# Indices on a second DMA queue, dense parts made compactly, and a reordered first stage, in an embedding interaction tower

**Profiler page.** How to read it: one execution, slowest core, us unless ns; L and a number is a source line. 1 busy time by engine, 2 the same in 40 slices (tenths; PEclk the granted TensorE clock), 3 DMA queues, 4 the chain that set the end, 5 groups by cost and what they waited for, 6 DMA issues and landing times. The chain is left out here.

```text
span 228.0 us, 4605 instructions
## 1 busy us (share of the span) xinstructions
PE 196.0 (86%) x1940; PEld 138.1 (61%) x1940; DVE 151.8 (67%) x158; ACT 58.0 (25%) x145; POOL 157.6 (69%) x164
## 2 busy tenths in 40 slices
PE   0009799999676999899899979989999999998995
PEld 0006366595242586387377448648787979796873
DVE  3439999999969839819918933982718365472630
ACT  2210355055310132131041122213231323232322
POOL 3777777777877777777777777777777777775000
PEclk9999999999997999999999999999999999999999
DMA  5999999979590289998999969918954940000000
GB/s 156 242 318 404 241 416 388 218 191 324 144 262 7 52 182 325 365 225 295 331 198 398 240 142 352 220 16 218 346 125 170 322 83 10 9 9 9 0 3 0
DMA packets 36490, 45.38 MB, mean 199 GB/s; under 512 B 26635, under 2 KB 29942, under 8 KB 33142
## 3 DMA queue, kind: packets, MB, share of 16 engines
q1 hardware_dynamic: 31328, 43.76, 62.8%
q0 software_dynamic: 5120, 1.32, 5.3%
q10 hardware_dynamic: 22, 0.01, 0.0%
HBM read 39.80 MB, written 5.28 MB: 198 GB/s over the span
## 5 line engine op out<-in xcount | busy, mean ns | idle before, releaser
L319 POOL DMA_INDIRECT e_nat<-in_tbl_dram,ids x160 | 157.4, 984 | 51.3 <-issue 48.4
L502 DVE TENSOR_TENSOR prod<-x_odd,bank 128x1024 f32<-128x1024 f32 (+1 forms) x30 | 45.4, 1570 | 32.8 <-issue 26.1
L502 DVE TENSOR_TENSOR prod<-x_even,bank 128x2048 f32<-128x2048 f32 (+1 forms) x25 | 44.7, 1854 | 24.4 <-issue 21.9
L601 PE MATMUL bank<-prod,c_all 128*32 128x128 f32 (+1 forms) x880 | 47.3, 331 | 6.2 <-DVE prod L502 6.2
L529 PE MATMUL bank<-late,small_parts 125*64 125x512 bf16 x216 | 36.1, 402 | 18.2 <-DVE late L479 17.7
L529 PEld LDWEIGHTS bank<-late,small_parts 125*64 125x64 bf16 x216 | 20.0, 113 | 33.0 <-issue 18.0
L479 DVE TENSOR_SCALAR late<-x_odd,const 125x2048 bf16<-125x2048 f16 x54 | 36.3, 743 | 2.9 <-DMA x_odd<-idx 2.9
L601 PEld LDWEIGHTS bank<-prod,c_all 128*32 128x32 f32 x880 | 24.7, 110 | 20.4 <-DVE prod L502 10.9
L628 PE MATMUL bank<-z,late 128*128 128x128 f32 (+1 forms) x176 | 32.3, 328 | 0.0
L639 PE MATMUL bank<-h,late 128*128 128x128 f32 (+1 forms) x176 | 30.4, 325 | 0.1
L639 PEld LDWEIGHTS bank<-h,late 128*128 128x128 f32 x176 | 26.1, 191 | 2.7 <-ACT h L401 0.3
(11 more groups left out here) (46 smaller groups left out, 116.8 us busy)
## 6 DMA issues: line engine op xcount, KB each, us to landing
x_even<-x_by_f SPq DMA_DIRECT2D x12, 1024.0 KB, 12.2
x_odd<-x_by_f SPq DMA_DIRECT2D x12, 1024.0 KB, 9.7
x_by_f<-x_t SPq DMA_DIRECT2D x32, 160.0 KB, 4.6
x_nat<-in_r_x_dram SPq DMA_DIRECT2D x8, 624.0 KB, 5.3
x_odd<-idx SPq DMA_DIRECT2D x6, 512.0 KB, 7.4
e_nat<-in_tbl_dram,ids POOLq DMA_INDIRECT x160, 2.8
prod<-n_dense_and_weights_dram SPq DMA_DIRECT2D x1, 1536.0 KB, 8.3
prod<-in_sel_a_dram SPq DMA_DIRECT2D x1, 1280.0 KB, 11.8
```

The source lines that it names most:

```text
L319: nc.gpsimd.indirect_dma_start(e_nat[:, g, n * D:(n + 1) * D], None, T[f"tbl_{t}"], bass.IndirectOffsetOnAxis(ap=ids[:, g, t:t + 1], axis= ...
L502: nc.vector.tensor_tensor(piece[n % NPR][:, 0:HALF_H * wd].rearrange("p (h n) -> p h n", n=wd), x, e, ALU.mult).then_inc(prod_ready, 1)
L601: ins = nc.tensor.matmul(zp[32 * q:32 * q + 32, half * W:half * W + wd], c_all[:, k, pair, :], piece[n % NPR][:, pair * wd:(pair + 1) * wd ...
```

**Starting point.**

| what | us |
|---|---|
| median of 3 runs | 230.67 |
| profiled execution, its own time | 229.84 |
| its span in the trace | 228.0 |
| TensorE busy, matmul | 196.0 |
| VectorE busy | 151.8 |
| ScalarE busy | 58.0 |
| GpSimd busy, nearly all of it gathers | 157.6 |
| first one-hot tile starts on VectorE | 15.66 |
| first product of unit 0 starts on VectorE | 64.84 |
| TensorE's wait for gathers at the transpose of unit 4 (136.50) | 1.04 |

**Reference program.**

```python
e = jnp.stack([tbl_0[ids[:, 0]], ..., tbl_15[ids[:, 15]]], axis=1)      # [2048, 16, 16]
A = jnp.repeat(r_x0, 16, axis=1)                                        # r_x0 is [2048, 39, 16]
Bm = jnp.repeat(e, 39, axis=2).reshape(b, 16 * 39, 16)
z = jnp.einsum('bnh,bnd,nk,khd,kd->bkh', A, Bm, alpha, w, hv[..., 0])
h = jnp.concatenate([z.reshape(b, -1), dense_ctx], axis=1)              # 256 + 16
h = jnp.maximum(h @ W_top1 + b_top1, 0.0)                               # 512
h = jnp.maximum(h @ W_top2 + b_top2, 0.0)                               # 256
return h @ W_top3
```

**Modification.** The indices of the small tables are loaded first, on ScalarE's DMA queue, which also stores their f16 copy and broadcasts the first two. SyncE now begins with the ids that the gathers use. The first load of x comes behind the indices; the two transposes of x move to after one-hot tiles 8 and 42 (from before the first and after 12). The third part of the small tables is made behind the first one-hot tile. The dense features and weights are loaded as 80 x 512 once, split into three parts there, stored to DRAM as bf16 and spread into `dense_parts` by 17 small DMAs. In unit 0 the transpose of the gathered rows comes four lookups ahead of the end, and its spreading waits for one copied bank of the last lookup at a time. The order of the gathers and of the last units is as it was.

```diff
-            sp.dma_start(idx_flat[:], T["small_ids"]...).then_inc(idx_in, 16)
             sp.dma_start(ids[:, 0:SUB], ids_rows[:, 0:SUB]).then_inc(ids_in[0], 16)
+            sp.dma_start(small[:], T["alpha_and_tables"]).then_inc(small_in, 16)
+            sp.dma_start(const[:], T["const"]).then_inc(const_in, 16)
+            sp.dma_start(ids[:, SUB:], ids_rows[:, SUB:]).then_inc(ids_in[1], 16)
+            sp.dma_start(vectors[:], T["vectors"]).then_inc(vectors_in, 16)
+            sp.wait_ge(idx_out, 16)
             load_x_nat(0)
...
+            for a in range(DENSE_BLOCKS + WEIGHT_BLOCKS):
+                sp.dma_start(dense[D * a:D * a + D], T["dense_and_weights"][0:D, DB * a:DB * a + DB]).then_inc(dense_in, 16)
             store_x_t(0)
             load_x_nat(2)
-            sp.dma_start(dense_w, T["dense_and_weights"]).then_inc(dense_in, 16)
             sp.wait_ge(x_t_out[0], 16 * X_GROUPS)
             for c in range(3):
                 load_x(c, 0)
-            store_x_t(1)
-            load_x_nat(3)
-            sp.wait_ge(x_t_out[1], 16 * X_GROUPS)
-            for c in range(3):
+            sp.wait_ge(dense_low, 1)
+            sp.dma_start(dense_dram, dense_part).then_inc(dense_out, 16)
+            for c in range(2):
                 last = LAST_OF_PAIR[c]
                 sp.wait_ge(oh_ready[last % NOH], last // NOH + 1)
+                if c == 0:
+                    store_x_t(1)
+                    load_x_nat(3)
+                    sp.wait_ge(x_t_out[1], 16 * X_GROUPS)
                 load_x(c, 1)
+            load_dense_parts()
+            last = LAST_OF_PAIR[2]
+            sp.wait_ge(oh_ready[last % NOH], last // NOH + 1)
+            load_x(2, 1)
...
# ScalarE
+            act.dma_start(idx_flat[:], T["small_ids"]...).then_inc(idx_in, 16)
+            act.wait_ge(idx_cast, 1)
+            act.dma_start(idx_dram..., idx_flat16[:]).then_inc(idx_out, 16)
...
-                nc.scalar.activation(dense_parts[:], dense_w, ACT.Copy).then_inc(dense_cast, 1)
+                nc.scalar.activation(dense_part[:, n], dense if n == 0 else dense_rest, ACT.Copy).then_inc(dense_cast, 1)
...
# VectorE
-                for cols, factor in ((slice(0, B), pick[:, n:n + 1]), (slice(B, B + N1), pick[:, 2 + n:3 + n]), (slice(B + N1, DW), -1.0)):
-                    nc.vector.scalar_tensor_tensor(out=out[:, cols], in0=dense_parts[:, cols], scalar=factor, in1=dense_w[:, cols],
-                                                   op0=ALU.mult, op1=ALU.add).then_inc(done, 1)
+                if n == 0:
+                    nc.vector.tensor_tensor(dense_rest, dense, dense_part[:, 0], ALU.subtract).then_inc(dense_left, 1)
+                else:
+                    nc.vector.tensor_tensor(dense_part[:, 2], dense_rest, dense_part[:, 1], ALU.subtract).then_inc(dense_low, 1)
...
# TensorE
+                if u == 0:
+                    pe.wait_ge(oh_kept, 4 * (NPAIR - 1) + c + 1)
+                else:
                     pe.wait_ge(prod_ready, NPIECE * (u - 1) + min(2 * (c + 1), NPIECE))
...
+                if n == FIRST_E_AFTER:
+                    pe.wait_ge(c_ready, 4)
+                    transpose_e(0)
             pe.wait_ge(sel_ready, 8)
-            pe.wait_ge(oh_kept, 4 * NPAIR)
-            pe.wait_ge(c_ready, 4)
```

More of the change, by code:

```diff
@@ L65 @@
 LOW = slice(4 * D, 6 * D)
+LOW_2 = slice(4 * D, 5 * D)
+DB = 512
+DENSE_BLOCKS, WEIGHT_BLOCKS = B // DB, N1 // DB
+DROWS = (DENSE_BLOCKS + WEIGHT_BLOCKS) * D
 DW = B + 2 * N1
@@ L81 @@
 LAST_OF_PAIR = [max(k for k, o in enumerate(OH_ORDER) if o[0] == n) for n in range(NPAIR)]
-X1_AFTER = 12
+X0_AFTER, X1_AFTER = 8, 42
+DENSE_LEFT_AFTER, DENSE_LOW_AFTER = 28, 33
 X_AHEAD = 3
@@ L90 @@
 ALPHA_AFTER, C_AFTER = LAST_OF_PAIR[0], LAST_OF_PAIR[1]
+FIRST_E_AFTER = NCH - 4
 WHOLE = 5
@@ L189, in interaction_tower @@
         al = prod[:, sel_a_f:sel_a_f + al_f].rearrange("p (k d r) -> p k d r", k=NPIECE, d=DD)
-        dense_w = prod[:, NPR * HALF_H * W - DW:]
+        dense_f = (NPR - 1) * HALF_H * W
+        dense = prod[0:DROWS, dense_f:dense_f + DB]
+        dense_rest = prod[0:DROWS, dense_f + DB:dense_f + 2 * DB]
+        dense_part = prod[0:DROWS, dense_f + 2 * DB:dense_f + 2 * DB + 3 * DB // 2].bitcast(BF16).rearrange("p (k n) -> p k n", k=3)
         idx2 = [x[:].bitcast(F16).rearrange("p (t b) -> p t b", b=B) for x in (x0_odd, x1_odd, x2_odd)]
@@ L217, in interaction_tower @@
         gathered_last = [sem(f"gathered_last{c}") for c in range(3)]
-        dense_in, dense_cast, dense_left, dense_ready = sem("dense_in"), sem("dense_cast"), sem("dense_left"), sem("dense_ready")
+        dense_in, dense_cast, dense_left, dense_low = sem("dense_in"), sem("dense_cast"), sem("dense_left"), sem("dense_low")
+        dense_out, dense_ready = sem("dense_out"), sem("dense_ready")
         small_hi, small_left, small_mid, small_lo = (sem(n) for n in ("small_hi", "small_left", "small_mid", "small_lo"))
@@ L238, in interaction_tower @@
         idx_dram = nc.dram_tensor("idx16", [NDENSE, B], F16, kind="Internal").ap()
+        dense_dram = nc.dram_tensor("dense_by_part", [DROWS, 3, DB], BF16, kind="Internal").ap()
         x_dram = nc.dram_tensor("x_by_f", [STEPS, XT * P, W], F32, kind="Internal").ap()
@@ L264, in load_x @@
                 sp.dma_start(xp[c][s % 2][:], src.to_broadcast([rows, times, HALF_H * W])).then_inc(x_in[c][s % 2], 16)
-            sp.dma_start(idx_flat[:], T["small_ids"].rearrange("t (a n) -> (t a) n", a=96 // NDENSE)).then_inc(idx_in, 16)
-            sp.dma_start(ids[:, 0:SUB], ids_rows[:, 0:SUB]).then_inc(ids_in[0], 16)
-            load_x_nat(0)
-            sp.dma_start(const[:], T["const"]).then_inc(const_in, 16)
-            sp.dma_start(small[:], T["alpha_and_tables"]).then_inc(small_in, 16)
@@ L271, in _, with load_dense_parts @@
[L271 to L276, removed]
+            def load_dense_parts():
+                sp.wait_ge(dense_out, 16)
+                by_feature = dense_dram.rearrange("(a f) k n -> f k a n", f=D)
+                for n, (part, w_part) in enumerate(DENSE_PARTS):
+                    rows = dense_parts[D * n:D * n + D]
+                    sp.dma_start(rows[:, 0:B].rearrange("f (a n) -> f a n", n=DB), by_feature[:, part, 0:DENSE_BLOCKS]).then_inc(dense_ready, 16)
+                    sp.dma_start(rows[:, B:B + N1].rearrange("f (a n) -> f a n", n=DB), by_feature[:, w_part, DENSE_BLOCKS:]).then_inc(dense_ready, 16)
+                sp.dma_start(dense_parts[LOW_2, B + N1:].rearrange("f (a n) -> f a n", n=DB), by_feature[:, 2, DENSE_BLOCKS:]).then_inc(dense_ready, 16)
@@ new lines, in _ @@
+            sp.dma_start(ids[:, 0:SUB], ids_rows[:, 0:SUB]).then_inc(ids_in[0], 16)
+            sp.dma_start(small[:], T["alpha_and_tables"]).then_inc(small_in, 16)
[3 more added lines that the diff above has]
+            sp.wait_ge(idx_out, 16)
+            load_x_nat(0)
+            for n in range(2, NDENSE):
@@ L277, in _ @@
                 sp.dma_start(idx[n], idx_dram[n:n + 1, :].to_broadcast([P, B])).then_inc(idx_all[n], 16)
-                if n == 1:
-                    sp.dma_start(vectors[:], T["vectors"]).then_inc(vectors_in, 16)
             sp.dma_start(sel_a_flat, T["sel_a"]).then_inc(sel_a_in, 16)
             sp.dma_start(sel_o_sb[:], T["const_b"][:, B_SO:B_SO + NOT * P]).then_inc(sel_o_in, 16)
+            load_x_nat(1)
+            for a in range(DENSE_BLOCKS + WEIGHT_BLOCKS):
+                sp.dma_start(dense[D * a:D * a + D], T["dense_and_weights"][0:D, DB * a:DB * a + DB]).then_inc(dense_in, 16)
@@ L335, in _ @@
         def _(act):
+            act.dma_start(idx_flat[:], T["small_ids"].rearrange("t (a n) -> (t a) n", a=96 // NDENSE)).then_inc(idx_in, 16)
+            act.wait_ge(idx_cast, 1)
+            act.dma_start(idx_dram.rearrange("t (a n) -> (t a) n", a=96 // NDENSE), idx_flat16[:]).then_inc(idx_out, 16)
             act.wait_ge(small_in, 16)
@@ L338, in _, with keep @@
             nc.scalar.activation(small_parts[:, :, 0, :], small[:], ACT.Copy).then_inc(small_hi, 1)
+            act.wait_ge(idx_out, 16)
+            for n in range(2):
+                act.dma_start(idx[n], idx_dram[n:n + 1, :].to_broadcast([P, B])).then_inc(idx_all[n], 16)
             act.wait_ge(small_left, 1)
             nc.scalar.activation(small_parts[:, :, 1, :], small_rest[:], ACT.Copy).then_inc(small_mid, 1)
-            def keep(n):
+            def keep(n, g):
                 last = LAST_OF_PAIR[n]
                 act.wait_ge(oh_used[last % NOH], last // NOH + 1)
-                for g in range(4):
-                    nc.scalar.activation(oh_t[:, n, g * 512:(g + 1) * 512], bank[g][:], ACT.Copy).then_inc(oh_kept, 1)
+                nc.scalar.activation(oh_t[:, n, g * 512:(g + 1) * 512], bank[g][:], ACT.Copy).then_inc(oh_kept, 1)
             def copy_sel():
@@ L376, in cast_dense @@
                 if n == 0:
-                    act.wait_ge(dense_in, 16)
+                    act.wait_ge(dense_in, 16 * (DENSE_BLOCKS + WEIGHT_BLOCKS))
```

(62 more changed lines are left out.)

**Effect.** The kernel now needs 4.4% more time.

The changed kernel takes 240.86 us (239.82 to 241.65, 6 runs) against 230.75 us of the kernel before on the same chip (229.8 to 231.46, 6 runs): a ratio of 1.0441, with a 95% interval of 1.0403 to 1.0479. It is slower by 4.4%, where 228.3 us had been forecast. Medians count every run, while ratios leave out the two slow runs of this record (over 1.5% above the fastest of the same kernel). The profiled execution took 240.48 us, its span 238.7 us.

What follows compares the result with a forecast made beforehand. GpSimd's unbroken row of gathers was taken to bound the kernel. About 0.4 us from the earlier ids and 2.0 us from less stretched gathers gave 2.4 us off 230.7, so 228.3 us, range 226.6 to 230.2.

Steps and rivals of the forecast that it cites:

- What sets the end: Tail: GpSimd's unbroken row of 160 gathers decides the end, not TensorE, which already waits 0.95 us in the last unit.
- the head's lead: Before unit 0: first product some 7 us earlier than 64.84 us, almost none of it kept at the end.
- The ids first: SyncE's start: ids load moves from second to first, so the first gather starts about 0.4 us earlier.
- The stretched gathers: Two gathers of 1.96 and 2.63 us near large VectorE subtractions: 2.0 of 2.7 us excess won with smaller ones.
- New waits eat only the head's lead: Unit 0 and its layers: 17 small dense loads, late x load and weights may hold them, costing only the lead.
- The strongest way to no gain: Stretched gathers not VectorE's doing and back elsewhere, or late weight loads putting TensorE behind its old place: about 231.0 us.

**Why the prediction was wrong.**

The main cause: two small subtractions on VectorE, put into the row of one-hot tiles, led to holds of GpSimd's gathers that last much longer than the subtractions. In the changed kernel two gathers took 4.33 and 6.87 us beside subtractions of 0.67 us, and the last of 160 gathers was issued 6.13 us later than before. With nothing but a transpose of 0.30 us added behind each subtraction the same gathers took 1.19 and 1.89 us, and the kernel 228.95 us instead of 240.86.

**What sets the end: right about the gathers, wrong about where the head's lead goes.** The prediction said that the gathers, not TensorE, decide the end, and that a shorter head would be lost in waits for them. The first product came 5.0 us earlier (7 estimated), and the kernel was still slower, through a wait for gathers of 8.09 us at unit 4 and none in the tail. The lead itself was gone before unit 1, in a wait for dense parts and at half clock. Loading the dense parts earlier brought TensorE to unit 3 some 3.4 us sooner, where it lost most of this in waits for gathers, and left the time at 240.64 us (one run). With a transpose behind each subtraction the end moved as the gathers did: the last gather was issued 1.46 us earlier than in the kernel before, the layers behind the last unit's second transpose started 1.46 us earlier too, and the kernel took 228.95 us, near the forecast.

**The ids first: right in size.** About 0.4 us was taken; the first gather starts 0.32 us earlier.

**The stretched gathers: this step failed.** The prediction saw that gathers are stretched next to large subtractions, and took the excess as something in proportion to them: 512 columns instead of 3072, so 2.0 of 2.7 us won. The two old stretches did vanish, but two new holds of 9.2 us in excess came, and their length is not in proportion to the operation: a hold can go on over the whole row of one-hot tiles behind it. With the subtractions in another form of instruction one gather was held for 10.84 us, over fourteen one-hot tiles; the same form with the dense loads moved forward gave 4.32 and 6.88 us, so the form does not decide it. In the kernel before, with two subtractions of 0.68 us added, one gather was held for 25.19 us, until VectorE stood idle, and the time rose from 231.48 to 250.8 us (one run). Instead of 2.4 us won on the row of gathers, 6.13 were lost.

The Trainium skill, page "SBUF — State Buffer", section "Who interferes with whom", names a port pair that VectorE and GpSimd share. A VectorE instruction with two inputs in SBUF contends there with GpSimd's reads; against VectorE's two-port modes, whoever issues first has the pair "for the whole instruction", and the other blocks. The trace agrees that a gather is held next to a two-input operation, but a lock of one instruction does not give the length: no VectorE instruction in the changed kernel's holds lasts over 0.75 us, and the holds last 4.33 and 6.87. Here the measurement decides: in this pattern a hold can outlast its instruction by a whole row of others. Whether the tiles of that row lock the gather out one after the other, no run here shows.

**From 6.1 to 10.7 us: not foreseen.** The hundredth gather, which unit 4 needs, was 6.12 us late. It was issued just behind 3 MB of x loads instead of ahead of them, and TensorE started unit 4 at 146.35 instead of 136.50, 9.85 us later. From its issue to the transposes that need it passed 6.88 us, where 3.15 passed before. With a transpose behind each subtraction it was again issued ahead of the loads, and 3.44 us passed; with only the dense loads moved forward it was behind them, and 7.44 us passed. That the loads delayed its landing fits this and the DMA share of 0.98 to 1.05, but the order was not changed by itself. During the wait of 8.09 us TensorE stood idle, and its granted clock was 0.50 from 145 to 150 us: eight matmuls of the first layer took 3.54 us, where 1.89 is the time at full clock. By the next layers of that unit it was 11.9 us behind; the wait for gathers in the last unit (0.95 us) then fell away, which makes up most of the step down to 10.6.

**New waits eat only the head's lead: nearly right.** TensorE waited 4.35 us for dense parts, ran unit 0's end at a granted clock of 0.50, and came to units 1 to 3 some 2.1 to 2.8 us later than before, a little worse than its old place. With the gathers freed, TensorE waited 1.25 us for the same late loads, and the kernel took 228.95 us.

**The other side.** The strongest way to no gain was put at 231.0 us, by gathers that are stretched elsewhere or late weights. That the stretch comes back was the right worry; the kernel took 10.1 us more than before, where 0.3 had been put.

**What stays open.** What catches a gather is not settled. All eight gathers that were held for over 4 us, in five kernels, started 0.13 or 0.14 us ahead of a subtraction's start or 0.09 to 0.14 us ahead of its end. But in the kernel before a gather that started 0.14 us ahead of the end of a subtraction of 128 x 512, with one-hot tiles behind it, took only 0.96 us. What lets a gather go was seen at transposes and at an idle VectorE; the hold of 4.33 us ended at 40.19, beside the second subtraction and without either. Whether the added transpose works by its kind, or by moving the tiles behind it by 0.23 us, was not separated.

**What to carry to other kernels.**

When GpSimd's gathers set the end, look at every VectorE operation with two inputs not for its own length but for what follows it without a pause: try it in front of a transpose, which freed the gathers here, and read the longest gather, not the mean. Before a change is credited with a shorter head, follow the slowest unbroken row (here 160 gathers) from its first to its last entry. A delay in such a row can grow downstream, by landing behind a bulk load and by an idle TensorE coming back at half clock.

**What the hardware showed that was not expected.**

- One gather held for 25.19 us beside a VectorE operation of 0.68 us, over more than twenty further operations.
- Under one-hot tiles alone the gathers are not held but keep step: in the changed kernel they start at 33.21, 34.53 and 35.86, every 1.32 to 1.33 us, and five tiles take 3.40 us from 32.68, so one gather goes with two tiles. Alone they start every 1.25 us (0.94 and 0.30 idle).
- Moving a load forward bought nothing even with the gathers freed (229.09 against 228.95 us, with intervals of the ratios that overlap).
